# A load released by the first gather, GpSimd's layer-norm constants split and interleaved with its weight parts, and one VectorE subtraction held until the first gather is issued

## The chip, the cores and the metric

The kernel runs on the 8 cores of one Trainium2 chip. Each core computes one sequence of the batch on its own; nothing passes between cores. The time is the device time of the slowest core in microseconds (us). In the profile TensorE is PE (its weight loads PEld), VectorE is DVE, ScalarE is ACT, GpSimd is POOL and SyncE is SP; "SPq" is the issue of a transfer on SP's queue.

## The reference

One layer of a small language model, for 8 sequences of 512 tokens (512 features):

```
x   = emb_table[ids] * sqrt(128) + positions          # gather, 512 x 128 per sequence
x   = x.T ; xc = conv1d(x_pad, conv_w, 3 taps) + conv_b
h   = concat(x, spos0.T @ softmax(x), xc, spos1.T @ softmax(xc))   # 4 x 128 rows by 512; softmax over the rows
u   = layernorm(h)
a   = layernorm(u) * gamma + beta                     # the z of the kernel, then affine
q, k, v = a @ Wq, a @ Wk, a @ Wv
h2  = softmax(causal(q k.T / sqrt(512))) @ v @ Wo + u + ...   # residuals
out = h2 + int8_quantised_linear(layernorm(h2)) + bias
```

In float32 throughout, up to the int8 part. The kernel multiplies Wq Wk^T and Wv Wo together first ("qk" and "vo"), which depend on no token.

## The kernel before, in words

All 512 tokens of a sequence are held in four blocks of 128. Every float32 product is made of three passes: each operand is split into a high part (rounded to the format of TensorE's fast float32 mode) and a low part (operand minus high part), and hi*hi, hi*lo and lo*hi are summed. ACT and DVE make the high parts, DVE and POOL the low parts.

Each engine runs one program written out by hand; the order of the calls at the end of its block is its order of work, and semaphores tie the engines together. An engine that waits holds back all that stands behind it in its order.

- SP issues the loads. The first two and a half chunks of Wq and Wk, the positions and the small weights go out at once; then SP waits for the third gather (`gathered[2]`), and behind that wait stand the fourth chunk of Wq/Wk (`pair(raw_qk, wqk, 3, ...)`), the four chunks of Wv/Wo (`raw_vo`), gamma, beta, and the feed-forward weights with a wait of their own.
- POOL makes constants, issues four gathers of embedding rows (`gather`, L322: 128 rows each, token block by token block), then computes the low half of Wv for chunks 0 to 3 (`wv_lo_part`, L329), then the small layer-norm operations (`ln_constants`, L343 to L353) for three groups of token blocks: block 0, blocks 1 and 2, block 3. Seven operations make a group: two for the scale of z (`vz`, `scale_z`), five for the scale and bias of u (`ve`, `r1`, `scale_u`, `mr`, `bias_u`). Then come the four `residual` operations (L358).
- PE, after its warm-up, does qk (L715, L723, four chunks), with the token work between them, then the first half of vo (`vo_first(c, term)`, L731: chunk c, term 0 = hi*hi, 1 = hi*lo of Wo, 2 = lo of Wv * hi). Term 2 of chunk c waits for `wv_lo_part(c)`. Its order near the end of this stage is (2,0) (2,1) (3,0) (2,2), `tok_ext(1)`, (3,1), (3,2), `vo_chunk(0)`, `z_t(0)`, `vo_chunk(1)`, `z_t(1)`, `vo_chunk(2)`, `z_t(2)`, `vo_chunk(3)`, `v_tile(0)` (L769) and so on. `z_t(i)` transposes the normalised block i.
- ACT makes Wv/Wo high parts as the chunks land (L435), and between chunk 1 and chunk 2 the exponentials of the second softmax (`tok_exp_rows(1)`, L454) and the copy `tok_ext(0)` of block 1 of h.
- DVE, in the stretch that matters: row maximum (L993), statistics of h (L1014, L1018), low parts of Wo (`wo_lo_part`, L942), the second softmax (L998, L1000), low part of the selection (`tok_sel_lo(1)`), low parts of qk (L1035), the means of blocks 1 and 2 (`h_means(3, 1)`, `h_means(3, 2)`), then `normalise(i)` (L1023), which waits for the group's `scale_z`.

Of the kernel before, what the change touches and what calls it, by code (L numbers as in the profile page):

```python
# [19 lines left out]
ALU = mybir.AluOpType  # L20
# [4 lines left out]
P = 128  # L25
# [14 lines left out]
PT_BLOCKS = NT * (NT + 1) // 2  # L40

LN_GROUPS = (slice(0, 1), slice(1, 3), slice(3, 4))
LN_STEPS = 7
LATE = (0, 1, 2, 3)
LAST = LATE[-1]
WARM_UPS = 34
# [12 lines left out]
def program(nc, x_idx, emb, pos, conv_w, conv_b, spos, wqk, wvo, gamma, beta, ffn_w, ffn_b, out):  # L59
    with ExitStack() as ctx:  # L60
        def sb(name, shape, dt=F32):
            return ctx.enter_context(nc.sbuf_tensor(name, shape, dt))

        def sem(name):
            return ctx.enter_context(nc.semaphore(name))


        idx = sb("idx", [P, NT], I32)
        pos_sb = sb("pos_sb", [P, NT, E])
        ident = sb("ident", [P, P])  # L70
        ident_bf = sb("ident_bf", [P, P], BF16)
# [42 lines left out]

        st_h = sb("st_h", [P, NT, 6])
        mv_h = sb("mv_h", [P, NT, 2])
        ln = sb("ln", [P, LN_STEPS, NT])
        z = sb("z", [P, NT, T])
        zt = sb("zt", [P, 2, NT, P])
        zt_hi = sb("zt_hi", [P, NT, T], F32R)  # L120
# [19 lines left out]
        q_bf = sb("q_bf", [P, NT, T], BF16)  # L140
        q_t = sb("q_t", [P, NT, T], BF16)

        vz, scale_z, ve, r1, scale_u, mr, bias_u = (ln[:, i, :] for i in range(LN_STEPS))
        hsum, sqsum, fve, fr, amax, fxs, yguard, finv = (fsm[:, i, :] for i in range(8))

        acc = [ctx.enter_context(nc.psum_tensor(f"acc{i}", [P, T], F32)) for i in range(4)]
# [29 lines left out]

        wk_hi_ready = sem("wk_hi_ready")
        wk2_hi_ready = sem("wk2_hi_ready")
        wqk_hi_ready = sem("wqk_hi_ready")
        wk_lo_ready = sem("wk_lo_ready")  # L180
        wq_lo_ready = sem("wq_lo_ready")
        wvo_hi_ready = sem("wvo_hi_ready")
        wvo_lo_ready = sem("wvo_lo_ready")
        wo_lo_ready = sem("wo_lo_ready")
        qk_ps = sem("qk_ps")
        qk_hi_ready = sem("qk_hi_ready")
        qk_lo_ready = sem("qk_lo_ready")
# [24 lines left out]

        h_stats = sem("h_stats")
        h_moments = sem("h_moments")
        ln_step = sem("ln_step")
        z_ready = sem("z_ready")
        z_ps = sem("z_ps")
        zt_ready = sem("zt_ready")
# [38 lines left out]
        last_ready = sem("last_ready")  # L257
        passed = {nc.gpsimd: sem("pool_passed"), nc.vector: sem("dve_passed")}

        block = ctx.enter_context(nc.Block())  # L260

        def lone_wait(eng, semaphore, value):

            eng.wait_ge(semaphore, value)
            eng.sem_inc(passed[eng], 1)


        @block.sync
        def _(sp):
            def pair(dst, src, c, loaded):  # L270
                sp.dma_start(dst[:, c, :, :], src[c * P:(c + 1) * P, :, :]).then_inc(loaded[c], 16)

            sp.dma_start(raw_qk[:, 0, 0, :], wqk[0:P, 0, :]).then_inc(q0_loaded, 16)
            sp.dma_start(idx[:, :], x_idx).then_inc(idx_loaded, 16)
            sp.dma_start(raw_qk[:, 1, 0, :], wqk[P:2 * P, 0, :]).then_inc(q1_loaded, 16)
            sp.dma_start(raw_qk[:, 1, 1, :], wqk[P:2 * P, 1, :]).then_inc(qk_loaded[1], 16)
            sp.dma_start(raw_qk[:, 2, 0, :], wqk[2 * P:3 * P, 0, :]).then_inc(q2_loaded, 16)
            sp.dma_start(raw_qk[:, 2, 1, :], wqk[2 * P:3 * P, 1, :]).then_inc(qk_loaded[2], 16)
            sp.dma_start(pos_sb[:, :, :], pos.rearrange("(j p) e -> p j e", p=P)).then_inc(pos_loaded, 16)
            sp.dma_start(conv_f[:, :, :], conv_w).then_inc(conv_loaded, 16)  # L280
            sp.dma_start(conv_bias[:, :], conv_b.rearrange("(p a) -> p a", a=1)).then_inc(conv_loaded, 16)
            sp.dma_start(spos_f[:, :, :], spos).then_inc(conv_loaded, 16)
            sp.wait_ge(gathered[2], 16)
            pair(raw_qk, wqk, 3, qk_loaded)
            for c in range(NT):
                pair(raw_vo, wvo, c, vo_loaded)
            sp.dma_start(gam[:, :], gamma).then_inc(affine_loaded, 16)
            sp.dma_start(bet[:, :], beta).then_inc(affine_loaded, 16)
            sp.wait_ge(wk_lo_ready, NT)
            sp.wait_ge(wq_lo_ready, NT)  # L290
            sp.dma_start(raw_f[:, :, :], ffn_w.rearrange("(c p) n -> p c n", p=P)).then_inc(fw_loaded, 16)
            sp.dma_start(fb_bc[:, :], ffn_b.rearrange("(a n) -> a n", a=1).to_broadcast([P, T]))\
              .then_inc(fb_loaded, 16)
# [9 lines left out]
        def _(pool):  # L303
# [15 lines left out]
            def gather():  # L319
                for j in range(NT):  # L320
                    lone_wait(pool, idx_loaded, 16)
                    pool.indirect_dma_start(  # L322
                        xs[:, j, :], None, emb,
                        bass.IndirectOffsetOnAxis(ap=idx[:, j:j + 1].bitcast(U32), axis=0)).then_inc(gathered[j], 16)

            def wv_lo_part(c):

# [1 line left out]
                pool.tensor_tensor(wvo_lo[:, c, 0, :], raw_vo[:, c, 0, :], wvo_hi[:, c, 0, :].bitcast(F32),  # L329
                                   ALU.subtract).then_inc(wvo_lo_ready, 1)  # L330

            def ln_constants(g):

                rows = LN_GROUPS[g]
                n = g * LN_STEPS  # L340
                m, v = mv_h[:, rows, 0], mv_h[:, rows, 1]
                lone_wait(pool, h_moments, rows.stop)
                pool.tensor_scalar(vz[:, rows], v, 1.0 + EPS, EPS * EPS, ALU.mult, ALU.add).then_inc(ln_step, 1)  # L343
                pool.wait_ge(ln_step, n + 1)
                pool.tensor_tensor(scale_z[:, rows], vz[:, rows], minus_half[:, rows], ALU.pow).then_inc(ln_step, 1)
                pool.tensor_scalar(ve[:, rows], v, 1.0, EPS, ALU.mult, ALU.add).then_inc(ln_step, 1)
                pool.wait_ge(ln_step, n + 3)
                pool.tensor_tensor(r1[:, rows], ve[:, rows], minus_half[:, rows], ALU.pow).then_inc(ln_step, 1)
                pool.wait_ge(ln_step, n + 4)
                pool.tensor_scalar(scale_u[:, rows], r1[:, rows], 1.0, 1.0, ALU.mult, ALU.add).then_inc(ln_step, 1)  # L350
                pool.tensor_tensor(mr[:, rows], m, r1[:, rows], ALU.mult).then_inc(ln_step, 1)
                lone_wait(pool, ln_step, n + 6)
                pool.tensor_scalar(bias_u[:, rows], mr[:, rows], -1.0, 0.0, ALU.mult, ALU.add).then_inc(ln_step, 1)  # L353

            def residual(i):

# [46 lines left out]

            constants()
            gather()
            for c in range(NT):
                wv_lo_part(c)
            ln_constants(0)
            ln_constants(1)
            ln_constants(2)  # L410
            pool.wait_ge(ln_step, len(LN_GROUPS) * LN_STEPS)
            for i in range(NT):
                residual(i)
            ffn_weight_max()
# [219 lines left out]
        def _(pe):  # L634
# [90 lines left out]

            def vo_first(c, term):

                pe.wait_ge(*((wvo_hi_ready, c + 1), (wo_lo_ready, c + 1), (wvo_lo_ready, c + 1))[term])
                l, r = ((wvo_hi, wvo_hi), (wvo_hi, wvo_lo), (wvo_lo, wvo_hi))[term]
                for j in range(2):  # L730
                    ins = pe.matmul(vo_bank[j][:, :], l[:, c, 0, cols(j)], r[:, c, 1, :],  # L731
                                    start=(c == 0 and term == 0), stop=(c == NT - 1 and term == 2))
                    if c == NT - 1 and term == 2:
                        ins.then_inc(vo_ps, 1)
# [157 lines left out]
            vo_first(2, 1)  # L892
            vo_first(3, 0)
            vo_first(2, 2)
            tok_ext(1)
            vo_first(3, 1)
            vo_first(3, 2)
            vo_chunk(0)
            z_t(0)
# [40 lines left out]
        def _(dve):  # L940
            def sub(dst, full, hi):
                return dve.tensor_tensor(dst, full, hi.bitcast(F32), ALU.subtract)  # L942
# [28 lines left out]
            def wq_lo_part(c):  # L971
                dve.wait_ge(wqk_hi_ready, c + 1)
                sub(wqk_lo[:, c, 0, :], raw_qk[:, c, 0, :], wqk_hi[:, c, 0, :]).then_inc(wq_lo_ready, 1)

            def wo_lo_part(c):
                dve.wait_ge(wvo_hi_ready, c + 1)
                sub(wvo_lo[:, c, 1, :], raw_vo[:, c, 1, :], wvo_hi[:, c, 1, :]).then_inc(wo_lo_ready, 1)
# [41 lines left out]

            def normalise(i):  # L1020

                dve.wait_ge(ln_step, LN_STEPS * (0, 1, 1, 2)[i] + 2)
                dve.tensor_scalar(z[:, i, :], h[:, i, :], mv_h[:, i, 0:1], scale_z[:, i:i + 1],  # L1023
                                  ALU.subtract, ALU.mult).then_inc(z_ready, 1)

# [175 lines left out]
            constant_parts()  # L1201
            wk_hi(0)
            wk_lo_part(0)
            wq_lo_part(0)
            wk_hi(1)
            wk_lo_part(1)
# [17 lines left out]
            h_means(1, 0)  # L1224
            wo_lo_part(1)
            tok_softmax(1)
            wo_lo_part(2)
            h_statistics(3, 1)
            tok_sel_lo(1)
            wo_lo_part(3)  # L1230
            qk_lo_part(0)
            qk_lo_part(1)
            h_means(3, 1)
            h_means(3, 2)
            normalise(0)
            qk_lo_part(2)
            h_statistics(4, 3)
# [119 lines left out]
```

## Time and profile before

| what | before |
|---|---|
| time, median of 3 runs | 92.0 us (91.19, 92.0, 97.37) |
| time of the profiled execution | 91.01 us |
| span of its slowest core (core 0) | 89.2 us |
| spans of the eight cores | 86.7 to 89.2 us |
| busy, core 0 | PE 79.7, PEld 64.2, DVE 64.5, ACT 43.0, POOL 42.2 us |
| bytes moved by the transfers | 7.49 MB |

A span runs from the first to the last instruction of one core's program; the time of the execution is 1.8 us longer than the longest span. Busy time of PE counts each matmul's modelled length, and matmuls overlap, so the pitch between starts is the better measure of what one costs.

### The profile page before, as it was taken

The page shows a single profiled execution, that of the slowest core. Times are in us where ns is not written, and L with a number is a line of the kernel's source. Part 1 is how long each engine was busy: PE and PEld are TensorE (multiplying, and loading weights), DVE is VectorE, ACT ScalarE, POOL GpSimd, SP SyncE. Part 2 cuts the span into 40 slices and gives each one's busy share as a digit, 9 for nine tenths or more (in the row PEclk, how much of TensorE's full clock was granted, in tenths as well). Part 3 has the DMA queues.
Part 4 walks back from the last instruction along what each step waited for, and adds up shares of the span by engine and source line. Part 5 has one row for each costly group of instructions (what it writes and reads, how often), then busy time and mean ns, then how long its engine had stood idle before and what let it go on. Part 6 is the DMA issues. An engine that isn't in the chain of part 4 may idle for free.

```text
span 89.2 us, 1327 instructions; the slowest of 8 cores (86.7 to 89.2 us)
## 1 busy us (share of the span) xinstructions
PE 79.7 (89%) x452; PEld 64.2 (72%) x452; DVE 64.5 (72%) x128; ACT 43.0 (48%) x95; POOL 42.2 (47%) x70
## 2 busy tenths in 40 slices
PE   5995599999999798999999999999999999998700
PEld 5973587768865485878799979889999767864400
DVE  0270879899667778998999299868657737889860
ACT  4240322974989609776082202341268548558200
POOL 5057800002535778889900520029983602677850
PEclk9999999999999999999999999999999999999995
DMA  1899935999999200000000000000000000030045
GB/s 22 285 155 178 323 125 101 220 309 242 279 233 278 110 0 4 0 0 7 7 0 0 0 0 0 0 0 7 0 0 0 0 0 0 0 118 0 0 159 194
DMA packets 4502, 7.49 MB, mean 84 GB/s; under 512 B 976, under 2 KB 2000, under 8 KB 4496
## 3 DMA queue, kind: packets, MB, share of 16 engines
q1 hardware_dynamic: 3936, 6.63, 27.5%
q10 hardware_dynamic: 432, 0.52, 1.6%
q0 software_dynamic: 128, 0.26, 0.9%
q8 instruction: 3, 0.05, 0.2%
q14 instruction: 3, 0.02, 0.1%
HBM read 6.36 MB, written 1.05 MB: 83 GB/s over the span
## 4 chain that ended last, share of the span: by engine, by line
PE 52%; DMA 18%; POOL 8%; issue 7%; ACT 6%; DVE 4%; SPq 1%; DVEq 0%; POOLq 0%
PE acc L639 13%; PE acc L769 13%; DMA raw_vo<-in_wvo 9%; PE tr L795 6%; DMA xs<-in_emb,idx 5%; DMA idx<-in_x_idx 4%; PE acc L866 3%; PE acc L746 3%; PE tok L795 3%; POOL wvo_lo L329 3%; PE acc L822 3%; PE acc L814 3%; PE acc L815 3%; ACT wvo_hi L435 2%; PE tok L758 2%
## 5 line engine op out<-in xcount | busy, mean ns | idle before, releaser
L329 POOL TENSOR_TENSOR wvo_lo<-raw_vo,wvo_hi 128x512 fp32r<-128x512 f32 x4 | 5.2, 1296 | 14.3 <-DVE wvo_lo L942 14.3
L435 ACT ACTIVATE wqk_hi<-acc 128x512 fp32r<-128x512 f32 x8 | 4.8, 598 | 12.9 <-PE acc L639 6.5
L639 PE MATMUL acc<-zt_hi,qk_hi 128*128 128x256 f32 x32 | 9.2, 286 | 0.0
L639 PE MATMUL acc<-zt_hi,qk_lo 128*128 128x256 f32 x32 | 9.0, 281 | 0.0
L639 PE MATMUL acc<-zt_lo,qk_hi 128*128 128x256 f32 x32 | 9.0, 281 | 0.0
L942 DVE TENSOR_TENSOR wqk_lo<-acc,wqk_hi 128x512 fp32r<-128x512 f32 x8 | 5.3, 679 | 3.7 <-ACT wqk_hi L435 3.7
L498 ACT ACTIVATE zt<-tok,bet,gam 128x128 f32<-128x128 f32 x16 | 6.0, 462 | 2.9 <-PE tok L758 2.9
L322 POOL DMA_INDIRECT xs<-in_emb,idx x4 | 4.9, 1216 | 4.1 <-DMA idx<-in_x_idx 3.2
L435 ACT ACTIVATE wqk_hi<-raw_qk 128x512 fp32r<-128x512 f32 x5 | 3.1, 630 | 6.7 <-DMA raw_qk<-in_wqk 6.7
L769 PE MATMUL acc<-vo_hi,zt_hi 128*128 128x512 f32 x16 | 6.4, 399 | 0.0
L715 PE MATMUL acc<-wqk_hi 128*128 128x512 f32 x16 | 4.6, 409 | 2.0 <-DVE wqk_hi L965 1.9
L769 PE MATMUL acc<-vo_hi,zt_lo 128*128 128x512 f32 x16 | 6.3, 397 | 0.0
L769 PE MATMUL acc<-vo_lo,zt_hi 128*128 128x512 f32 x16 | 6.3, 396 | 0.0
L369 POOL TENSOR_SCALAR raw_qk<-raw_qk 128x512 f32<-128x512 f32 x4 | 2.5, 619 | 7.8 <-DVE raw_qk L1198 7.8
L639 PEld LDWEIGHTS acc<-zt_lo,qk_hi 128*128 128x128 f32 x32 | 6.0, 189 | 0.0
L639 PEld LDWEIGHTS acc<-zt_hi,qk_hi 128*128 128x128 f32 x32 | 6.0, 189 | 0.0
L639 PEld LDWEIGHTS acc<-zt_hi,qk_lo 128*128 128x128 f32 x32 | 6.0, 189 | 0.0
L942 DVE TENSOR_TENSOR wqk_lo<-raw_qk,wqk_hi 128x512 fp32r<-128x512 f32 x8 | 5.3, 689 | 0.1
L389 POOL TENSOR_TENSOR raw_qk<-raw_qk,fb_bc 128x512 f32<-128x512 f32 x4 | 5.1, 1280 | 0.4 <-DVE raw_vo L1087 0.4
L435 ACT ACTIVATE wvo_hi<-raw_vo 128x1024 fp32r<-128x1024 f32 x4 | 4.3, 1065 | 1.7 <-DMA raw_vo<-in_wvo 1.7
L715 PEld LDWEIGHTS acc<-wqk_hi 128*128 128x128 f32 x16 | 2.8, 188 | 3.1 <-issue 2.3
L378 POOL TENSOR_SCALAR fsm<-fsm 128x1 f32<-128x1 f32 x4 | 1.0, 254 | 7.9 <-ACT h L534 7.6
(187 smaller groups left out, 241.0 us busy)
## 6 DMA issues: line engine op xcount, KB each, us to landing
raw_vo<-in_wvo SPq DMA_DIRECT2D x4, 512.0 KB, 8.6
raw_qk<-in_wqk SPq DMA_DIRECT2D x5, 256.0 KB, 4.5
raw_qk<-in_ffn_w SPq DMA_DIRECT2D x1, 1024.0 KB, 9.4
out<-raw_vo SPq DMA_DIRECT2D x3, 256.0 KB, 2.2
raw_qk<-in_wqk SPq DMA_DIRECT2D x1, 512.0 KB, 5.0
raw_qk<-in_wqk ACTq DMA_DIRECT2D x1, 256.0 KB, 3.6
pos_sb<-in_pos SPq DMA_DIRECT2D x1, 256.0 KB
fb_bc<-in_ffn_b SPq DMA_DIRECT2D x1, 256.0 KB, 9.6
```

Of the source, the lines that this page charges most:

```text
L322: pool.indirect_dma_start(xs[:, j, :], None, emb, bass.IndirectOffsetOnAxis(ap=idx[:, j:j + 1].bitcast(U32), axis=0)).then_inc(gathered[j] ...
L329: pool.tensor_tensor(wvo_lo[:, c, 0, :], raw_vo[:, c, 0, :], wvo_hi[:, c, 0, :].bitcast(F32), ALU.subtract).then_inc(wvo_lo_ready, 1)
L389: pool.tensor_tensor(h2b[:, i, :], h2[:, i, :], fb_bc[:, :], ALU.add).then_inc(h2b_ready, 1)
L435: return act.activation(dst, src, ACT.Copy, **kw)
L498: ins = act.activation(zt[:, i % 2, c, :], z_bank[i % 2][:, cols(c)], ACT.Identity, bias=bet[:, c:c + 1], scale=gam[:, c:c + 1])
L639: ins = pe.matmul(out_ap, l, r, start=(n == 0), stop=(n == len(terms) - 1))
L715: pe.matmul(acc[j][:, :], l[:, c, 0, cols(j)], r[:, c, 1, :], start=(c == 0 and n == 0), stop=False)
L746: ins = pe.matmul(vo_bank[j][:, :], l[:, c, 0, cols(j)], r[:, c, 1, :], start=(c == 0 and n == 0), stop=(c == NT - 1 and n == 2))
L769: ins = pe.matmul(acc[i % 2][:, :], l[:, c, cols(i)], r[:, c, :], start=(c == 0 and n == 0), stop=(c == NT - 1 and n == 2))
L795: pe.matmul(s_bank[i][:, 0:w], l[:, c, cols(i)], r[:, c, 0:w], start=(c == 0 and t == 0), stop=False)
L814: pe.matmul(o_bank[i][:, :], pt_hi[:, PT_AT[i] + k, :], v_hi[:, k, :], start=(k == 0), stop=False)
L942: return dve.tensor_tensor(dst, full, hi.bitcast(F32), ALU.subtract)
```

## The change

SP waits for the first gather in place of the third. POOL sets a small tile (`issued`) behind the first gather's issue and raises `gather_issued`; DVE waits for that ahead of `wq_lo_part(0)`. The seven layer-norm operations of a group are split into `ln_for_z` (two) and `ln_for_u` (five) with a semaphore each, and POOL's order becomes: low part of Wv chunk 0, z of group 0, chunk 1, z of group 1, u of groups 0 and 1, chunk 3, z and u of group 2. The low part of Wv's chunk 2 goes to DVE (`wv2_lo_part`). DVE takes the statistics and means of blocks 1 and 2 earlier, and PE does `vo_first(3, 1)` ahead of `tok_ext(1)`.

```diff
-LN_STEPS = 7
+LN_ROWS = 7
+Z_STEPS = 2
+U_STEPS = 5
...
+        V_LOW = ((wvo_lo_ready, 1), (wvo_lo_ready, 2), (wv2_lo_ready, 1), (wvo_lo_ready, 3))
...
-            sp.wait_ge(gathered[2], 16)
+            sp.wait_ge(gathered[0], 16)
             pair(raw_qk, wqk, 3, qk_loaded)
...
                         bass.IndirectOffsetOnAxis(ap=idx[:, j:j + 1].bitcast(U32), axis=0)).then_inc(gathered[j], 16)
+                    if j == 0:
+                        pool.memset(issued[:, :], 0.0).then_inc(gather_issued, 1)
...
-            def ln_constants(g):
+            def ln_for_z(g):
                 rows = LN_GROUPS[g]
-                n = g * LN_STEPS
+                lone_wait(pool, h_moments, rows.stop)
+                pool.tensor_scalar(vz[:, rows], mv_h[:, rows, 1], 1.0 + EPS, EPS * EPS, ALU.mult, ALU.add)\
+                    .then_inc(ln_z_step, 1)
+                pool.wait_ge(ln_z_step, g * Z_STEPS + 1)
+                pool.tensor_tensor(scale_z[:, rows], vz[:, rows], minus_half[:, rows], ALU.pow).then_inc(ln_z_step, 1)
+
+            def ln_for_u(g):
+                rows = LN_GROUPS[g]
+                n = g * U_STEPS
                 m, v = mv_h[:, rows, 0], mv_h[:, rows, 1]
...
             constants()
             gather()
-            for c in range(NT):
-                wv_lo_part(c)
-            ln_constants(0)
-            ln_constants(1)
-            ln_constants(2)
-            pool.wait_ge(ln_step, len(LN_GROUPS) * LN_STEPS)
+            wv_lo_part(0)
+            ln_for_z(0)
+            wv_lo_part(1)
+            ln_for_z(1)
+            ln_for_u(0)
+            ln_for_u(1)
+            wv_lo_part(3)
+            ln_for_z(2)
+            ln_for_u(2)
+            pool.wait_ge(ln_u_step, len(LN_GROUPS) * U_STEPS)
...
-                pe.wait_ge(*((wvo_hi_ready, c + 1), (wo_lo_ready, c + 1), (wvo_lo_ready, c + 1))[term])
+                pe.wait_ge(*((wvo_hi_ready, c + 1), (wo_lo_ready, c + 1), V_LOW[c])[term])
...
             vo_first(2, 2)
+            vo_first(3, 1)
             tok_ext(1)
-            vo_first(3, 1)
             vo_first(3, 2)
...
+            def wv2_lo_part():
+                sub(wvo_lo[:, 2, 0, :], raw_vo[:, 2, 0, :], wvo_hi[:, 2, 0, :]).then_inc(wv2_lo_ready, 1)
...
-                dve.wait_ge(ln_step, LN_STEPS * (0, 1, 1, 2)[i] + 2)
+                dve.wait_ge(ln_z_step, Z_STEPS * ((0, 1, 1, 2)[i] + 1))
...
             wk_lo_part(0)
+            dve.wait_ge(gather_issued, 1)
             wq_lo_part(0)
...
             tok_softmax(1)
+            h_statistics(3, 1)
             wo_lo_part(2)
-            h_statistics(3, 1)
+            wv2_lo_part()
+            h_means(3, 1)
+            h_means(3, 2)
+            wo_lo_part(3)
             tok_sel_lo(1)
-            wo_lo_part(3)
             qk_lo_part(0)
             qk_lo_part(1)
-            h_means(3, 1)
-            h_means(3, 2)
             normalise(0)
```

## Rows read from the trace of the kernel before

**Rows 1.** Busy time by stretch, core 0: stretch, length, busy (count) per engine, PEclk

```profile
39.00:80.00 41.00, 41.00 (x256) 35.34 (x255) 31.70 (x57) 19.00 (x43) 19.01 (x27) 1.00 0.02 8
```

**Rows 2.** Timeline of PE, core 0: start, length, what, [idle before, releaser]

```profile
9.84 1.16 PE L715 MATMUL acc<-wqk_hi 128*128 128x512 f32 x4 [1.94 <-DVE wqk_hi L965]
...
12.66 1.07 PE L715 MATMUL acc<-wqk_hi 128*128 128x512 f32 x4
...
30.81 0.74 PE L731 MATMUL tr<-wvo_hi,wvo_lo 128*128 128x512 f32 x2 [0.54 <-POOL wvo_lo L329]
...
35.20 0.66 PE L758 MATMUL tok<-ident,z 128*128 128x128 f32 x4 [0.44 <-DVE z L1023]
```

**Rows 3.** Timeline of SP, POOL and DVE around the gathers, core 0

```profile
13.52 0.33 SPq L271 DMA_DIRECT2D raw_qk<-in_wqk  x1
...
5.46 1.80 POOL L322 DMA_INDIRECT xs<-in_emb,idx  x1 [3.17 <-DMA idx<-in_x_idx]
7.57 0.94 POOL L322 DMA_INDIRECT xs<-in_emb,idx  x1 [0.30 <-issue]
...
4.80 1.29 DVE L942 TENSOR_TENSOR wqk_lo<-raw_qk,wqk_hi 128x512 fp32r<-128x512 f32 x2
...
12.81 0.29 DVE L988 SCALAR_TENSOR_TENSOR xs<-xs,pos_sb 128x128 f32<-128x128 f32 x1 [0.37 <-DMA xs<-in_emb,idx]
```

**Rows 4.** Timeline of ACT, core 0, second chunk of Wv/Wo and second softmax

```profile
22.26 1.06 ACT L435 ACTIVATE wvo_hi<-raw_vo 128x1024 fp32r<-128x1024 f32 x1 [1.30 <-DMA raw_vo<-in_wvo]
23.23 0.32 ACT L454 ACTIVATE tok<-tok,nmx 128x128 f32<-128x128 f32 x1
```

**Rows 5.** Timeline of DVE, core 0, 21 to 31 us

```profile
21.60 0.69 DVE L993 TENSOR_REDUCE nmx<-tok 128x4 f32<-128x512 f32 x1
22.20 0.68 DVE L1014 BATCH_NORM_STATS2 st_h<-h 128x6 f32<-128x512 f32 x1
...
24.96 0.69 DVE L1000 TENSOR_TENSOR ex<-tok,ersum 128x512 f32<-128x512 f32 x1
...
30.51 0.24 DVE L1018 BATCH_NORM_AGGREGATE mv_h<-st_h 128x2 f32<-128x6 f32 x2
```

**Rows 6.** Timeline of POOL, core 0, last weight part and layer-norm operations

```profile
29.48 1.28 POOL L329 TENSOR_TENSOR wvo_lo<-raw_vo,wvo_hi 128x512 fp32r<-128x512 f32 x1 [1.23 <-DVE wvo_lo L942]
...
31.78 0.20 POOL L346 TENSOR_SCALAR ln<-mv_h 128x1 f32<-128x1 f32 x1
...
33.58 0.19 POOL L343 TENSOR_SCALAR ln<-mv_h 128x2 f32<-128x2 f32 x1
...
34.65 0.19 POOL L346 TENSOR_SCALAR ln<-mv_h 128x2 f32<-128x2 f32 x1
...
37.33 0.19 POOL L343 TENSOR_SCALAR ln<-mv_h 128x1 f32<-128x1 f32 x1
```

**Rows 7.** Span of core 1, and timelines of its ACT, DVE and PE

```profile
core 1: 88.9 us, clock 1.000
...
23.29 0.34 ACT L454 ACTIVATE tok<-tok,nmx 128x128 f32<-128x128 f32 x1 [0.42 <-DVE nmx L993]
...
25.05 0.69 DVE L1000 TENSOR_TENSOR ex<-tok,ersum 128x512 f32<-128x512 f32 x1
...
30.42 0.73 PE L731 MATMUL tr<-wvo_hi,wvo_lo 128*128 128x512 f32 x2
```

**Rows 8.** Busy time by stretch, behind the last matmul: core 4 (two), core 1

```profile
84.27:85.60 1.33, 0.00 (x0) 0.00 (x0) 1.19 (x4) 0.00 (x0) 1.16 (x1) 1.00 0.51 194
85.60:88.60 3.00, 0.00 (x0) 0.00 (x0) 0.00 (x0) 0.00 (x0) 0.00 (x0) 0.50 0.48 176
...
84.50:88.86 4.36, 0.00 (x1) 0.00 (x0) 1.21 (x4) 0.00 (x0) 1.16 (x1) 1.00 0.48 180
```

**Rows 9.** Timeline of PE, core 1, first and last of twelve matmuls of qk

```profile
6.04 2.05 PE L715 MATMUL acc<-wqk_hi 128*128 128x512 f32 x4 [1.19 <-ACT wqk_hi L435]
...
10.88 1.09 PE L715 MATMUL acc<-wqk_hi 128*128 128x512 f32 x4
```

More of the change, by code:

```diff
@@ L68, in program @@
         idx = sb("idx", [P, NT], I32)
+        issued = sb("issued", [P, 1])
         pos_sb = sb("pos_sb", [P, NT, E])
@@ L116, in program @@
         mv_h = sb("mv_h", [P, NT, 2])
-        ln = sb("ln", [P, LN_STEPS, NT])
+        ln = sb("ln", [P, LN_ROWS, NT])
         z = sb("z", [P, NT, T])
@@ L141, in program @@
         q_t = sb("q_t", [P, NT, T], BF16)
-        vz, scale_z, ve, r1, scale_u, mr, bias_u = (ln[:, i, :] for i in range(LN_STEPS))
+        vz, scale_z, ve, r1, scale_u, mr, bias_u = (ln[:, i, :] for i in range(LN_ROWS))
         hsum, sqsum, fve, fr, amax, fxs, yguard, finv = (fsm[:, i, :] for i in range(8))
@@ L178, in program @@
         wk2_hi_ready = sem("wk2_hi_ready")
+        gather_issued = sem("gather_issued")
         wqk_hi_ready = sem("wqk_hi_ready")
@@ L184, in program @@
         wo_lo_ready = sem("wo_lo_ready")
+        wv2_lo_ready = sem("wv2_lo_ready")
         qk_ps = sem("qk_ps")
@@ L214, in program @@
         h_moments = sem("h_moments")
-        ln_step = sem("ln_step")
+        ln_z_step = sem("ln_z_step")
+        ln_u_step = sem("ln_u_step")
         z_ready = sem("z_ready")
@@ L330, in wv_lo_part @@
                                    ALU.subtract).then_inc(wvo_lo_ready, 1)
-            def ln_constants(g):
+            def ln_for_z(g):
                 rows = LN_GROUPS[g]
-                n = g * LN_STEPS
-                m, v = mv_h[:, rows, 0], mv_h[:, rows, 1]
[L342 to L353, printed above, removed]
@@ new lines, in ln_for_z @@
+                lone_wait(pool, h_moments, rows.stop)
[6 more added lines that the diff above has]
+                n = g * U_STEPS
+                m, v = mv_h[:, rows, 0], mv_h[:, rows, 1]
+                pool.tensor_scalar(ve[:, rows], v, 1.0, EPS, ALU.mult, ALU.add).then_inc(ln_u_step, 1)
+                pool.wait_ge(ln_u_step, n + 1)
+                pool.tensor_tensor(r1[:, rows], ve[:, rows], minus_half[:, rows], ALU.pow).then_inc(ln_u_step, 1)
+                pool.wait_ge(ln_u_step, n + 2)
+                pool.tensor_scalar(scale_u[:, rows], r1[:, rows], 1.0, 1.0, ALU.mult, ALU.add).then_inc(ln_u_step, 1)
+                pool.tensor_tensor(mr[:, rows], m, r1[:, rows], ALU.mult).then_inc(ln_u_step, 1)
+                lone_wait(pool, ln_u_step, n + 4)
+                pool.tensor_scalar(bias_u[:, rows], mr[:, rows], -1.0, 0.0, ALU.mult, ALU.add).then_inc(ln_u_step, 1)
```

## The prediction

> **What bounds the kernel now.** I read the busy times by stretch first, then PE's timeline for its idle times, then the timelines of the engines that PE waits for, and last the same places on a second core. From 39 to 80 us PE is busy for all of 41 us [rows 1]; a microsecond won or lost there by DVE, ACT or POOL changes nothing, and one that PE loses before 39 us is not made up behind it. So only PE's waits ahead of `v_tile(0)` count. The three longest: 1.94 us at 9.84 for the second chunk of Wk, 0.54 us at 30.81 for POOL's low part of Wv chunk 3, and 0.44 us at 35.20 for z of block 1 [rows 2]. The change doesn't touch the first. It is aimed at the other two, at most 0.98 us, with some overlap losses of a tenth each around them that no row prices.
>
> **The load released earlier.** SP issues the fourth chunk of Wq/Wk at 13.52; DVE's first use of a gathered block, which waited for the first gather and no longer for an engine, is at 12.81 [rows 3]. The wait for gather 0 thus brings the load, and the four Wv/Wo chunks, gamma and beta queued behind it on SP, forward by about 0.71 us. The bounds are 0 (the gathers land together) and 1.6 (0.71 plus the 0.86 below). The load then competes with gathers 1 to 3, 64 KB each; I take nothing for that and put 0.5 us into the upper end.
>
> What it buys: ACT's high part of Wv/Wo chunk 1 at 22.26 waited 1.30 us for its transfer, and the exponentials start behind it at 23.23 [rows 4]. They also need DVE's maximum, ready at 21.60 + 0.69 = 22.29 [rows 5]. So they can start at 23.23 - 0.71 = 22.52: the full 0.71. On core 1 they start at 23.29 behind that maximum itself, not a transfer [rows 7]; there the gain is 0.
>
> **The hold on DVE.** Gather 0 takes POOL 1.80 us, the next 0.94; beside the first, DVE ran two subtractions from 4.80 to 6.09 [rows 3]. Holding the second until gather 0 is issued can save it 1.80 - 0.94 = 0.86 us, but the subtraction then lies beside gather 1 and can cost that as much; the memset adds about 0.1. I take 0 for gathers 1 to 3. Behind the held subtraction stand DVE's parts of chunk 1; they wait for a transfer anyway, and PE's first third-term product may start up to half a microsecond late, covered by its 1.94 us of idle before 9.84 [rows 2]. Where a core lacks that idle time, up to 0.5 us shows.
>
> **POOL's new order, which decides.** PE's last product of `vo_first` now waits for `wv_lo_part(3)`, and in front of that in POOL's queue stand `ln_for_z(1)`, `ln_for_u(0)` and `ln_for_u(1)`, the first of which waits for DVE's means of blocks 1 and 2. Behind the waiting matmul is all of PE's program.
>
> When the means come, core 0: the second softmax ends at 24.96 + 0.69 = 25.65 [rows 5], less 0.71 = 24.94. Then DVE does the statistics, the low part of Wo chunk 2 and the new low part of Wv chunk 2, each at a spacing of 0.60 (21.60 to 22.20), and two means, 0.24 [rows 5]: 24.94 + 1.80 + 0.24 = 26.98. The subtraction that DVE takes over is on this path, so I do not count its 0.60 again.
>
> What POOL then does, by start-to-start spacing [rows 6]: z of group 1, 33.58 to 34.65, 1.07; u of group 0, 31.78 to 33.58, 1.80; u of group 1, 34.65 to 37.33, 2.68, or 1.80 if it runs like group 0's; the weight part, 1.28. The nearest row for what is lost when DVE runs beside these operations is that 2.68 against 1.80, 0.88 us. DVE's subtraction for Wo chunk 3 and its `normalise` will lie beside this chain, so I charge 0.88 once; the bounds are 0 and twice that. With 0.1 us for the signals: 26.98 + 0.1 + 1.07 + 1.80 + 1.80 + 1.28 + 0.88 = 33.91. PE starts this product at 30.81 now, and was ready for it at 30.81 - 0.54 = 30.27 [rows 2]. It starts 3.1 us later, after a stall of some 3.6 us. The 0.44 us wait for z at 35.20 goes, since z of block 1 is ready long before PE gets there. Core 0: +3.1 - 0.44 = +2.66, span 89.2 + 2.66 = 91.9.
>
> Core 1: softmax end 25.05 + 0.69 = 25.74, no gain from the load, means at 27.78, weight part done at 27.78 + 6.93 = 34.71, against 30.42 now [rows 7]: +4.29 - 0.44 = +3.85, span 88.9 + 3.85 = 92.7. The slowest core is then 3.5 us longer than 89.2, and its stall is over 4 us.
>
> The Trainium skill (SBUF — State Buffer, "Who interferes with whom") says that VectorE and GpSimd share a pair of ports, that a VectorE instruction with two SBUF inputs excludes a GpSimd instruction that reads SBUF and the other way round, and that whichever starts first keeps the ports for its whole length. By that the weight part, once started, is not stretched and VectorE waits instead, so the charge of 0.88 would fall only on the short operations ahead of it; with 0.6 in its place the sum is 0.3 us less, which lies inside the range.
>
> **The clock.** A stall of this length is new in the middle of this kernel. Behind the last matmul, core 4's granted clock fell to 0.50 after 1.33 us without a matmul; core 1's held 1.00 for 4.36 us [rows 8]. The 1.94 us idle time at 9.84 passed without slow matmuls [rows 2]. So a stall of 3.6 to 4.3 us is longer than some cores need to fall to 1.2 GHz and shorter than the longest time that one held; with eight cores and the slowest one counting, I expect a fall to be in the result. Its price: after its early wait core 1's twelve matmuls of qk took from 6.04 to 10.88, 4.84 us [rows 9], the same twelve on core 0 from 9.84 to 12.66, 2.82 us [rows 2]: 2.0 us lost before the clock was up. Bounds are 0 (no fall) and 2.0; I take 1.7, since the fall can come early in the stall and part of the low time then passes in it.
>
> The Trainium skill (TensorE: Matmul & The Clock Gate, "Why this matters for your kernels") warns against idle gaps between bursts of matmuls, since a long enough gap puts the clock back to half. No row of before shows a fall between two matmuls in the middle of the kernel; by the rule the time is the forecast below, without it the first rival's.
>
> **Sum.** 91.0 (the profiled execution, 1.8 us over its span) + 3.5 + 1.7 = 96.2 us. The profiled execution lies 0.2 under the lowest and 1.0 under the median of the runs shown, 92.0.
>
> **The rivals.**
>
> 1. *The stall without a fall of the clock.* For: core 1's 4.36 us at 1.00 [rows 8]. Against: core 4, and eight cores to choose from. 91.0 + 3.5 = 94.5; without the charge of 0.88, 93.6.
>
> 2. *Not slower: the weight part comes in time.* Place: `wv_lo_part(3)`. It would have to be done by PE's 30.27, so the means would have to come by 30.27 - 6.0 = 24.2. Then both waits go and the time is 91.0 - 0.98 = 90.0; between 24.2 and 25.2 it is about level. Against: the exponentials cannot start before 22.29, and the means need the softmax, the statistics and two subtractions behind them. For: only that POOL's spans may shrink in another order, but five of six microseconds would have to go.
>
> 3. *The load is not earlier, or hurts.* If gather 0 lands with the others, or the load delays gathers 1 to 3 on a core where they come late, core 0 loses its 0.71 and a late core 0.5 more: 96.2 + 0.5 to 1.2, about 97.
>
> **How the numbers follow.** Forecast 0.60, rival 1 0.22, rival 2 0.08, rival 3 0.10. Two per cent is about what a measurement of this kernel can tell from no change, 1.8 us. The forecast and rival 3 are slower by more; of rival 1 I give 0.04 to "within 2%", for its low end; rival 2 is half within 2% and half faster or near it, so I give 0.03 to faster. Slower 0.86, same 0.11, faster 0.03. Range: from 93.3 (rival 1 without collisions, a little of the load's gain on every core) to 98.0 (both bounds of collision and clock, or rival 3).
>
> **What would show it.** In the changed kernel's profile: PE's L731 product waiting 3 us or more for POOL's `wvo_lo`, near 30 to 34 us; three runs of small operations on POOL between the means and that weight part; no wait for z at PE's second z transpose; a PEclk below 1.00 in a window that follows the stall, or matmuls at twice their pitch. The load shows in SP's L271 issue before 13 us. I am wrong if the weight part is done before PE asks for it, if the small operations take well under 4 us together, or if the clock holds on all eight cores, in that order of weight.

## The result and the profile after

| | before | after |
|---|---|---|
| median | 91.59 us (90.64 to 97.37, 4 runs) | 98.09 us (97.45 to 98.92, 4 runs) |
| profiled execution | 91.01 us | 98.92 us |
| spans of the cores, profiled execution | 86.7 to 89.2 us | 93.1 to 97.1 us |

The ratio is 1.0777 [1.049, 1.1064]: slower. Here and below a ratio leaves out executions whose slowest cores ran long at a lower clock or that lie over 1.5% above the kernel's fastest, and a median does not, so the two need not divide into each other. The forecast was 96.2 us with a top of 98.0; the measured median lies 1.9 above the one and 0.1 above the other.

From the page of the changed kernel (core 4, the slowest): its span, the granted clock in 40 slices, and the group of `vo_first` (busy, mean ns of one, idle time before it).

```profile
span 97.1 us, 1329 instructions; the slowest of 8 cores (93.1 to 97.1 us)
...
PEclk9999999669999998599999999999999999999998
...
L745 PE MATMUL tr<-wvo_hi,wvo_lo 128*128 128x512 f32 x8 | 3.1, 479 | 4.4 <-POOL wvo_lo L339 4.4
```

`vo_first` waited 4.4 us for POOL, where [rows 2] show 0.54, and the clock fell twice: in the eighth and ninth slice (17 to 22 us) and in the sixteenth and seventeenth (36 to 41 us). The second fall is on every core; the first, near 18 us, is on core 4 alone.

Core 1 is an ordinary core. Its PE timeline in the changed kernel (start, length, what, [idle before, releaser]):

```profile
29.52 0.39 PE L653 MATMUL tok<-sel_hi,spos_lo 128*128 128x512 f32 x1
34.73 1.22 PE L745 MATMUL tr<-wvo_hi,wvo_lo 128*128 128x512 f32 x2 [4.82 <-POOL wvo_lo L339]
...
40.40 0.60 PE L772 MATMUL tok<-ident,z 128*128 128x128 f32 x4
...
44.06 0.40 PE L783 MATMUL acc<-vo_hi,zt_hi 128*128 128x512 f32 x1
```

PE was done with what it could do at 29.9 and started the last product at 34.73, against 30.42 before [rows 7]. The transposes of z no longer wait [rows 2]. `v_tile(0)` starts at 44.06; from there to the end of the span it is 50.0 us, and on the cores of both kernels 50.0 to 50.5. All that was lost was lost ahead of `v_tile(0)`. The POOL timeline of core 1 shows what PE waited for:

```profile
27.92 0.43 POOL L346 TENSOR_SCALAR ln<-mv_h 128x2 f32<-128x2 f32 x1 [1.80 <-DVE mv_h L1035]
...
29.23 0.19 POOL L356 TENSOR_SCALAR ln<-mv_h 128x1 f32<-128x1 f32 x1
...
31.21 0.19 POOL L356 TENSOR_SCALAR ln<-mv_h 128x2 f32<-128x2 f32 x1
...
33.12 1.55 POOL L339 TENSOR_TENSOR wvo_lo<-raw_vo,wvo_hi 128x512 fp32r<-128x512 f32 x1
```

These are the three runs of small operations (z of group 1, u of group 0, u of group 1), then the weight part. Core 1 by stretch (length, then busy time and count of PE, PEld, DVE, ACT, POOL, then PEclk, DMA share, GB/s):

```profile
30.50:32.00 1.50, 0.00 (x0) 0.00 (x0) 1.35 (x5) 0.04 (x1) 1.14 (x5) 1.00 0.05 11
32.00:34.70 2.70, 0.00 (x0) 0.00 (x0) 1.56 (x4) 0.00 (x0) 2.40 (x5) 0.50 0.01 3
34.70:38.80 4.10, 4.07 (x11) 3.19 (x12) 0.00 (x0) 0.00 (x0) 3.40 (x9) 0.50 0.00 2
38.80:44.06 5.26, 5.26 (x30) 4.38 (x28) 3.23 (x6) 4.37 (x11) 0.89 (x2) 1.00 0.00 0
```

The clock fell to 1.2 GHz inside the stall and stayed there for 4.1 us of work behind it: 11 matmuls in that stretch, 30 in the next of 5.26 us.

On core 4 something else came first. Its timelines of SP, POOL, DVE and PE, in this order:

```profile
11.53 0.33 SPq L279 DMA_DIRECT2D raw_qk<-in_wqk  x1
...
11.54 0.94 POOL L330 DMA_INDIRECT xs<-in_emb,idx  x1 [0.30 <-issue]
...
12.90 0.29 DVE L1005 SCALAR_TENSOR_TENSOR xs<-xs,pos_sb 128x128 f32<-128x128 f32 x1 [0.30 <-DMA xs<-in_emb,idx]
17.41 0.29 DVE L1005 SCALAR_TENSOR_TENSOR xs<-xs,pos_sb 128x128 f32<-128x128 f32 x1 [4.22 <-DMA xs<-in_emb,idx]
...
17.76 0.47 PE L670 MATMUL tr<-ident,xs 128*128 128x128 f32 x1 [2.87 <-DVE xs L1005]
...
38.10 1.19 PE L745 MATMUL tr<-wvo_hi,wvo_lo 128*128 128x512 f32 x2 [4.42 <-POOL wvo_lo L339]
```

SP issued the released load in the same moment in which POOL began to issue the fourth gather. The fourth block of tokens came 4.5 us behind the third, PE stood for 2.87 us, and all of the first chain moved back: the restart is at 38.10, where the other seven cores have 33.4 to 35.2.

### The profile page after: what moved, and what is told of

It reads as the page before. It is cut to its first block, busy times and chain, and to the rows that moved or that the text cites. A ratio compares the mean times of both kernels' runs of the same rounds, so it can differ in the third digit from the quotient of the medians.

```text
span 97.1 us, 1329 instructions; the slowest of 8 cores (93.1 to 97.1 us)
## 1 busy us (share of the span) xinstructions
PE 81.5 (84%) x452; PEld 66.6 (69%) x452; DVE 65.7 (68%) x129; ACT 42.8 (44%) x95; POOL 40.4 (42%) x70
## 4 chain that ended last, share of the span: by engine, by line
PE 58%; DMA 11%; POOL 9%; issue 7%; DVE 6%; ACT 5%; SPq 0%; DVEq 0%; POOLq 0%; ACTq 0%
PE acc L653 12%; PE acc L783 12%; PE acc L760 7%; DMA xs<-in_emb,idx 6%; PE tr L809 5%; DMA idx<-in_x_idx 5%; POOL xs L330 3%; PE tok L691 3%; PE acc L880 3%; PE tok L809 3%; PE acc L836 2%; PE acc L828 2%; PE acc L829 2%; PE tok L772 2%; POOL wvo_lo L339 2%
## 5 line engine op out<-in xcount | busy, mean ns | idle before, releaser
L339 POOL TENSOR_TENSOR wvo_lo<-raw_vo,wvo_hi 128x512 fp32r<-128x512 f32 x3 | 4.1, 1381 | 13.5 <-DVE wvo_lo L956 13.5
L1045 DVE CAST zt_hi<-zt 128x512 fp32r<-128x512 f32 x4 | 2.2, 544 | 7.1 <-ACT zt L512 7.1
L745 PE MATMUL tr<-wvo_hi,wvo_lo 128*128 128x512 f32 x8 | 3.1, 479 | 4.4 <-POOL wvo_lo L339 4.4
L368 POOL TENSOR_SCALAR h<-h,ln 128x512 f32<-128x512 f32 x4 | 3.0, 766 | 6.2 <-DVE z L1040 6.1
```

## The experiments

**Theory:** the loss is POOL's order, in which five plus five small operations for u stand ahead of `wv_lo_part(3)`, and the fall of the clock that follows the stall. **Rival theories:** the early load or the hold pays part of it; the stall costs without the clock.

### The one call moved, and the load put back

e1_wv3_first, the changed kernel with `wv_lo_part(3)` ahead of the u operations:

```diff
             ln_for_z(1)
+            wv_lo_part(3)
             ln_for_u(0)
             ln_for_u(1)
-            wv_lo_part(3)
```

> The changed kernel with one move on POOL: the low part of Wv chunk 3 ahead of the u operations of groups 0 and 1. Theory A (PE's stall of 4.7 us for that weight part, and the fall of the clock that it brings, are the loss): the weight part is done near 29.5 us, PE waits under 0.5 us for it, the granted clock stays at 1.00 between 20 and 80 us on the cores whose fourth gather comes in time, and the slowest core loses 4.7 to 5.0 of stall and up to 2.6 of low clock less: 98.1 - 7 = about 91 us. Theory B (the early load delays the fourth gather on some core and that sets the slowest core): a core with a gather wait of several us stays, 94 to 95 us.

e2_load_third, the changed kernel with the load behind the third gather again:

```diff
-            sp.wait_ge(gathered[0], 16)
+            sp.wait_ge(gathered[2], 16)
```

> The changed kernel with SP waiting for the third gather again. Theory A: the stall of 4.7 us and two low stretches of the clock stay; only the excess of a late core goes, 96 to 97.5 us. Theory B: the slowest core's excess over the other cores (97.1 against a median of 94.4 in the changed kernel's profile) was the gather wait, so no core waits more than 1 us for a gather and the time falls by 2 to 3 us, to about 95.5.

e4_wv3_load_third, both edits:

> Both mends together: the low part of Wv chunk 3 ahead of the u operations, and SP waiting for the third gather. Theory A and B together say that nothing of the loss is left: no stall over 0.7 us after 10 us on any core and no wait for z of block 1, so 0 to 1 us under the kernel before, 90.5 to 91.5 us. If the loss had another cause (the hold on VectorE, or the subtraction it took over): 92.5 us or more.

| | median us | ratio to before |
|---|---|---|
| e1, weight part first | 90.21 (89.88 to 90.55) | 0.9869 [0.9812, 0.9926] |
| e2, load behind the third gather | 96.48 (96.27 to 96.82) | 1.0569 [1.0508, 1.063] |
| e4, both | 90.31 (90.04 to 90.43) | 0.9882 [0.9832, 0.9932] |

PE's timeline of e1, core 1:

```profile
29.31 0.73 PE L745 MATMUL tr<-wvo_hi,wvo_lo 128*128 128x512 f32 x2 [0.28 <-POOL wvo_lo L339]
...
36.75 0.40 PE L783 MATMUL acc<-vo_hi,zt_hi 128*128 128x512 f32 x1
```

The restart is 5.4 us earlier than in the changed kernel, and restart to `v_tile(0)` takes 7.44 us against 9.33. With that one call moved the loss is gone, with the early load (e1) and without it (e4, against e2). The rest of the change, with that call in place, comes out 1.2 to 1.3% below before; the intervals lie under 1, but the difference is under the 2% that counts as faster. e2, with the stall left in and the load put back, is 1.6 us under the changed kernel's 98.09: the load has a part in the loss. In e1 the early load still strikes: on cores 5 and 6 the fourth block came 2.4 and some 3 us behind the third, and core 6 has the longest span, 88.7 us.

### What the clock costs

e3_filled, the changed kernel, and e9_filled_load_third, the same on e2, with matmuls in the stall whose result nothing reads:

```diff
+            def fill(count):
+                for _ in range(count):
+                    pe.matmul(tok[1][:, :], wvo_hi[:, 0, 0, 0:P], wvo_hi[:, 0, 1, :], start=True, stop=True)
...
             tok_ext(1)
+            fill(20)
             vo_first(3, 2)
```

> The changed kernel with 20 added matmuls of 128x512 (0.23 us each, 4.6 us) on PE ahead of the product that waits, into a bank that is free then; the stall is filled and not shortened. Theory A: the clock no longer falls near 33 us and the low stretch of 3.4 to 6.8 us after the stall, which cost 1.7 to 2.6 us, goes: 95.5 to 96.5 us, matmuls of the second half of vo at 0.23 us pitch and not 0.43. If the low clock cost nothing beyond the stall: 98 us as before.

> The kernel with SP on the third gather and the stall left in (96.5 us in the run before), plus the 20 added matmuls of 128x512 that fill the stall. No core has a late gather now, so the difference is the clock alone. If the low stretches of 3.4 and 6.8 us behind the stall cost what they slow down (PE at half pitch until the clock is up), the slowest core gains 1.7 to 2.6 us: 94 to 94.8 us, granted clock 1.00 on all cores until the end. If the low clock were hidden by other waits: 96 us or more.

e3: 96.36 us (95.14 to 98.73), ratio 1.0448 [1.0371, 1.0526]. No clock fell behind the stall. Six spans are 91.4 to 92.9; cores 5 and 6 are at 95.0 and 95.2, and on them the fourth gathered block came 4.6 and 3.9 us behind the third (in use at 17.85 and 16.68). So e3 mixed the two causes, and e9 was run without the early load: 95.48 us (95.08 to 96.46), 1.0478 [1.0401, 1.0554]; it ran on another chip than e2. Spans by die, e2 first, then e9:

```profile
die 0 (median of its cores): 94.4 us, clock 0.963
die 1 (median of its cores): 93.4 us, clock 0.970
```

```profile
die 0 (median of its cores): 92.0 us, clock 0.992
die 1 (median of its cores): 92.1 us, clock 0.994
```

And e9's PE timeline, then a stretch by busy time, both core 0:

```profile
30.08 4.73 PE L752 MATMUL tok<-wvo_hi 128*128 128x512 f32 x20
34.66 0.62 PE L745 MATMUL tr<-wvo_hi,wvo_lo 128*128 128x512 f32 x2
```

```profile
35.00:42.00 7.00, 7.00 (x39) 5.79 (x38) 3.27 (x6) 4.41 (x11) 3.31 (x7) 1.00 0.00 1
```

The restart is as late as in e2 and the clock is full. From restart to `v_tile(0)` every core of e9 takes 7.3 to 7.5 us, the cores of e2 9.0 to 10.1. That the clock has a price apart from the wait is shown: 1.6 to 2.7 us on a core. Less of it reaches the time: a middle core gains 1.3 to 2.4 us, the slowest 1.3 (94.8 to 93.5), the median 1.0, against the 1.7 to 2.6 I expected. Core 3, the slowest of e9, restarts at 35.94, 0.5 us later than any core of e2.

e8_u1_late, on e2, with only u of group 0 ahead of the weight part:

```diff
             ln_for_u(0)
+            wv_lo_part(3)
             ln_for_u(1)
-            wv_lo_part(3)
```

> SP on the third gather, and of the two runs of u operations only group 0's stands ahead of the low part of Wv chunk 3; group 1's follows it. Theory A (the stall is the sum of what stands ahead): PE's wait shrinks by one run of u operations, 1.8 us, from 4.6 to 4.9 down to 2.7 to 3.1 us; without a fall of the clock that is about 92.3 to 92.9 us, with a fall on the slowest core 94 to 95. If the wait hung on something else in that chain (VectorE's means, the ports): it stays over 4 us and the time over 95.5.

93.52 us (93.36 to 94.26), 1.0257 [1.0192, 1.0322]. The wait is 2.1 to 2.5 us and not 2.7 to 3.1, and the clock fell on four cores (0, 1, 3, 7) and not on the other four. PE timelines of e8, core 0 and then core 2:

```profile
32.16 0.73 PE L745 MATMUL tr<-wvo_hi,wvo_lo 128*128 128x512 f32 x2 [2.12 <-POOL wvo_lo L339]
...
41.18 0.39 PE L783 MATMUL acc<-vo_hi,zt_hi 128*128 128x512 f32 x1
...
31.51 0.73 PE L745 MATMUL tr<-wvo_hi,wvo_lo 128*128 128x512 f32 x2 [2.12 <-POOL wvo_lo L339]
...
38.95 0.40 PE L783 MATMUL acc<-vo_hi,zt_hi 128*128 128x512 f32 x1
```

The same wait, 9.02 us to `v_tile(0)` with the fall and 7.44 without: 1.6 us. Neither of my two expectations fitted whole: the wait was shorter than both said, and the time came out between the two cases.

### What the load costs

e5_load_alone, the kernel before with the early load alone:

```diff
-            sp.wait_ge(gathered[2], 16)
+            sp.wait_ge(gathered[0], 16)
```

> The kernel before with only SP's wait changed to the first gather. If the earlier load alone pays (0.26 to 1.8 us earlier by core): PE's wait of 0.5 us for chunk 3 shrinks, 0.3 to 0.7 us faster than before. If it delays the fourth gather: a core with a wait of 1 us or more for its fourth block, and level or slower, up to 2.5 us.

91.91 us (90.4 to 98.16), ratio 0.9973 [0.993, 1.0015]: no difference. But in its profile core 2 is at 90.8 us, the others at 88.0 to 89.1, and its fourth block came 4.6 us behind the third (on cores 1 and 6 2.9 and 3.2). And two of its thirteen executions (96.25, 96.44), which the ratio leaves out, have a single core at 94.4 and 94.6 and no other above 89.5; in the 23 executions of the kernel before beside it no lone core is above 91.2. Of these two only spans are known.

e13_changed is the changed kernel again, e14_load_fourth, on the same chip, the changed kernel with the load behind the fourth gather:

```diff
-            sp.wait_ge(gathered[0], 16)
+            sp.wait_ge(gathered[3], 16)
```

> The changed kernel itself, beside the next one on the same chip. If the early load is the part of the loss that the sum left out: 97.5 to 98.5 us, 1 us or more above the kernel with the load behind the fourth gather, and in the profile at least one core whose fourth gathered block is used over 2 us after the third. If it is not: 96 to 97 us, level with that kernel.

> The changed kernel with SP waiting for the fourth gather: no byte of the load can stand ahead of a gather. Stall and low clock stay. If the early load is the rest of the loss: 96.2 to 97.0 us, fourth block used at most 1.7 us after the third on every core. If the load's earlier start is worth more than the gathers' delay: slower than the changed kernel.

e13: 98.35 us (96.71 to 99.27), 1.0609 [1.0546, 1.0672]. e14: 97.6 us (96.7 to 98.31), 1.0634 [1.0577, 1.0691]. By the ratios there is no difference; by the medians over all executions it is 0.75 us, less than the 1 us expected, and e14 is above the 96.2 to 97.0 expected of it. Three of e13's six executions (99.27, 99.16, 99.08) each have a single core at 97.3 to 97.5 us and no other above 95.8; none of e14's six has a core above 96.5. The one of the three that was profiled, core 1's POOL, SP and DVE:

```profile
11.66 0.94 POOL L330 DMA_INDIRECT xs<-in_emb,idx  x1 [0.27 <-issue]
...
12.13 0.33 SPq L279 DMA_DIRECT2D raw_qk<-in_wqk  x1
...
17.47 0.29 DVE L1005 SCALAR_TENSOR_TENSOR xs<-xs,pos_sb 128x128 f32<-128x128 f32 x1 [4.02 <-DMA xs<-in_emb,idx]
```

and e14's core 4, whose fourth block is the latest there:

```profile
11.47 1.39 POOL L330 DMA_INDIRECT xs<-in_emb,idx  x1 [0.30 <-issue]
...
14.44 0.33 SPq L279 DMA_DIRECT2D raw_qk<-in_wqk  x1
...
14.44 0.29 DVE L1005 SCALAR_TENSOR_TENSOR xs<-xs,pos_sb 128x128 f32<-128x128 f32 x1 [1.04 <-DMA xs<-in_emb,idx]
```

On both cores the fourth gather was issued at about 11.5; with the load half a microsecond behind it the block came at 17.47, without the load at 14.44. For the other two long executions of e13 only spans are known, so the same cause is likely there and not shown.

e14 does not only take the collision away. Its load is also later, and on core 4, its slowest, that shows: ACT, then DVE behind it, wait for a chunk of Wv/Wo.

```profile
21.86 2.24 ACT L449 ACTIVATE wvo_hi<-raw_vo 128x1024 fp32r<-128x1024 f32 x2 [1.06 <-DMA raw_vo<-in_wvo]
...
22.95 0.69 DVE L956 TENSOR_TENSOR wvo_lo<-raw_vo,wvo_hi 128x512 fp32r<-128x512 f32 x1 [1.11 <-ACT wvo_hi L449]
```

The row maximum and the second softmax stand behind this subtraction in DVE's order. So the 0.75 us sets the collision against a late load and is not the collision's price alone.

e12_load_at_once, the kernel before with no wait ahead of the load at all:

```diff
-            sp.wait_ge(gathered[2], 16)
```

> The kernel before without SP's wait for a gather: the fourth chunk of Wq/Wk and all of Wv/Wo (2.5 MB) are issued straight behind the small weights, ahead of every gather. If a load that stands ahead of a gather delays it (the cause put down for the fourth gather of the changed kernel), all four gathers land microseconds late on most cores: gathered blocks used 2 to 6 us later than the 12.8 to 13.7 us of before, PE waiting for them at its first token transposes, 94 to 98 us. If gathers and loads only share the bandwidth packet by packet: a delay under 1 us and 91 to 92 us.

97.01 us (96.17 to 103.78), 1.0543 [1.0454, 1.0633]. The blocks were used between 13.3 and 19.6 us, those of core 6 at 14.73, 16.59, 17.98 and 19.47, and the clock fell near 18 to 20 us on every core. The wait that the change loosened was there for a reason, and without it the loss is 5.4%.

e10_nohold is e1 without the hold (the first three lines below), e11_two_waits is e10 with a second wait of SP's:

```diff
-                    if j == 0:
-                        pool.memset(issued[:, :], 0.0).then_inc(gather_issued, 1)
...
-            dve.wait_ge(gather_issued, 1)
...
             pair(raw_qk, wqk, 3, qk_loaded)
+            sp.wait_ge(gathered[NT - 1], 16)
             for c in range(NT):
                 pair(raw_vo, wvo, c, vo_loaded)
```

> Weight part of chunk 3 first, SP on the first gather, no hold. If the early load is harmless once POOL's order is mended: within 0.3 us of the same kernel with SP on the third gather (e7_split_alone). If the early load delays the fourth gather on some core in most executions: 0.5 to 2.5 us slower than that one, with a core whose fourth gathered block is used 1 us or more after the third.

> e10_nohold with a second wait on SP: the fourth chunk of Wq/Wk (512 KB) behind the first gather, Wv/Wo behind the fourth. If it is the load's bytes ahead of the fourth gather that delay it, at most 512 KB can be ahead: the fourth gathered block is used at most 2 us after the third on any core and no execution is several us off, 90.0 to 90.7 us. If the order of these transfers doesn't matter: spread and time as e10_nohold, 91.0.

e10: 90.96 us (89.92 to 97.32), 0.9932 [0.989, 0.9975]; that is 0.5 us over the same kernel with the load behind the third gather (e7 below, 90.43), and in its profile one core's fourth block came 2.8 us behind the third. e11: 92.05 us (90.28 to 98.14), 0.9874 [0.9796, 0.9951]; on cores 0, 4 and 7 the fourth block still came 2.3 to 2.6 us behind the third, more than the 2 expected, with a single chunk of 512 KB ahead of it. So the size of what is queued is not all of it. Placing the load against the gathers is more to the point. I set the issue of the load against the start of the fourth gather's issue on every core of every profile:

| load's issue after the fourth gather's | cores | fourth block behind the third |
|---|---|---|
| load waits for the first gather, 0 to 1.20 us after | 20 | 2.3 to 4.6 us on 19, 0.4 on one |
| load waits for the first gather, 1.27 us and more | 36 | 0.2 to 1.1 us |
| load waits for the third or fourth gather, 1.25 us and more | 64 | 0.2 to 1.7 us |

(56 cores of seven kernels, 64 of eight.) The fourth gather's own issue was as late as 11.94 us among the 64, and as late as 11.97 among the 20, so a late gather alone does not make a late block. Why the packets of the gather wait for those of the load, and not the other way round, no run here separates.

### What the hold does

e6_hold_alone is the kernel before with these lines added (and the tile and semaphore for them), e7_split_alone is e4 with them taken away:

```diff
+                    if j == 0:
+                        pool.memset(issued[:, :], 0.0).then_inc(gather_issued, 1)
...
             wk_lo_part(0)
+            dve.wait_ge(gather_issued, 1)
             wq_lo_part(0)
```

> The kernel before with only the hold: POOL's small tile behind the first gather and VectorE's wait for it. The first gather takes 1.29 in place of 1.80 us and the second 1.37 in place of 0.94, so the last is issued within 0.2 us of before; PE gets a wait of up to 0.83 us near 8 us that is covered where the next chunk's transfer is late. Level with before, or up to 0.8 us slower; faster only if the earlier first gather lands the others earlier.

> Weight part of chunk 3 first, SP on the third gather, and no hold: VectorE's first low part of Wq runs as before, POOL sets no tile. What is left of the change is the earlier operations for z and VectorE's share. If the hold costs on balance (PE's new wait of 0.83 us near 8 us for that low part on most cores, and the second gather at 1.37 in place of 0.94 us): 89.6 to 90.2 us, a few tenths under the 90.3 with the hold. If the hold gains on balance (first gather 1.29 in place of 1.80 us): 90.5 to 91.

e6: 91.39 us (90.92 to 93.18), 1.0005 [0.9972, 1.0037]. e7: 90.43 us (89.62 to 91.13), 0.9892 [0.983, 0.9954], like e4. Timelines of e6, core 2, POOL and then PE:

```profile
6.26 1.29 POOL L324 DMA_INDIRECT xs<-in_emb,idx  x1 [3.97 <-DMA idx<-in_x_idx]
7.87 1.36 POOL L324 DMA_INDIRECT xs<-in_emb,idx  x1 [0.19 <-issue]
...
8.46 1.20 PE L719 MATMUL acc<-wqk_hi,wqk_lo 128*128 128x512 f32 x4 [0.67 <-DVE wqk_lo L946]
```

Gather 0's issue fell from 1.80 to 1.29 us and gather 1's rose from 0.94 to 1.36 [rows 3]; PE waits 0.67 us for the held subtraction, which the total does not show. Net nothing.

## Why the prediction was right or wrong

**The POOL chain** was right. On core 1 the restart was forecast at 34.71 and came at 34.73: z from 27.92 to 29.23 (1.31), u of group 0 to 31.21 (1.98), u of group 1 to 33.12 (1.91), weight part and restart to 34.73 (1.61). Each is 0.1 to 0.3 over its price, 0.86 together: the 0.88 charged once, spread over four. That the total agrees to 0.02 is luck, as the charge was one row with bounds of 0 and twice its size. The wait for z went, as forecast.

**The fall of the clock** was right as a step and a little small in price. It fell on all eight cores. Restart to `v_tile(0)`, less the 7.44 us at full clock, gives 1.4 us (core 2) to 2.6 (core 6), 2.0 in the mean, against 1.7 with a bound of 2.0; four cores are above that bound. The bound came from one early stretch of one core [rows 9], and one instance is no bound. What a core pays depends on when the fall comes: on core 2 the granted clock was low from about 34.8 to 38.2, on core 6 from about 33.0 to 40.0, with restarts at 35.12 and 34.34. The Trainium skill (TensorE: Matmul & The Clock Gate, "Why this matters for your kernels") warns of such gaps; the trace agrees here, with one core that stood apart: in e13 core 0 waited 3.22 us for POOL at 33.16, its clock stayed at 1.00, and its span was 90.7 us. That is rival 1's step, a stall without a fall, on one core. Its PE timeline and a stretch behind it:

```profile
33.16 0.73 PE L745 MATMUL tr<-wvo_hi,wvo_lo 128*128 128x512 f32 x2 [3.22 <-POOL wvo_lo L339]
```

```profile
33.00:41.00 8.00, 7.84 (x40) 6.50 (x41) 4.48 (x8) 4.68 (x12) 4.80 (x11) 1.00 0.01 2
```

**The load is the step that failed.** "The load then competes with gathers 1 to 3, 64 KB each; I take nothing for that and put 0.5 us into the upper end." The load did come earlier (12.31 on core 0, 13.52 before [rows 3]), but the 0.71 us it was to bring did not show. On core 0 the fourth block was in use at 15.58, not 13.74, the means were done at 28.23, not 26.98, and the restart was at 35.24, not 33.91. On core 4 the restart was 3.39 us behind the 34.71 forecast for the slowest core. That makes the 2.7 us by which core 4's 97.1 us exceeds the forecast span of 94.4 (92.7 + 1.7): +3.39, less 0.14 for the clock (1.56 against 1.7), less 0.56 in small differences behind the restart (0.20 from there to `v_tile(0)` at full clock, 0.36 from `v_tile(0)` to the end). The five cores whose fourth block was in time have spans of 93.1 to 94.4; with the 1.8 us around the span the longest of them gives 96.2, the forecast. That it agrees so closely is luck: this is core 6, where a restart 0.4 us early and 0.5 us less behind it offset a clock that cost 0.9 more than the 1.7. Rival 3 named this mechanism, at 0.5 to 1.2 us and a chance of 0.10; it was to be priced at about 3 us of the span on the core that it strikes. Of the median it is 0.75 us by e13 against e14, which has a late load instead, and 1.6 by the first result against e2; the share stays open between these.

The early load need not be the whole difference. e2, with the load where it was, is at 96.48, but e14, on another chip, at 97.6: its slowest core has no late gather, a restart at 35.87 (1.16 later than forecast, with the wait of 1.11 for the late load on the way) and 2.3 us for the clock. The slowest of eight cores can take the upper end of both terms, and I had priced the terms on two cores.

The rows that would have told it were in the trace of before, here core 1's POOL and SP:

```profile
11.79 0.94 POOL L322 DMA_INDIRECT xs<-in_emb,idx  x1 [0.27 <-issue]
...
13.12 0.33 SPq L271 DMA_DIRECT2D raw_qk<-in_wqk  x1
```

The fourth gathers begin to be issued at 10.03 to 11.79 us over the cores, and the load follows at 12.35 to 13.52, 1.33 us behind on core 1. Moving it 0.7 us forward puts it within 1.2 us of the gather on such cores.

**The hold** at nothing was right, with both halves as argued and about half as large as the 0.86 named: 0.51 us saved on the first gather, 0.42 given back on the second. **Rival 2** (in time, not slower) fell: on core 1 the means came at 27.7 and not at 24.2.

**Ports.** The prediction weighed the Trainium skill (SBUF — State Buffer, "Who interferes with whom"): of two instructions of VectorE and GpSimd that need the shared ports, the one that starts first keeps them for its whole length. Timelines of core 0: the changed kernel's DVE and POOL, then e1's POOL and DVE.

```profile
30.52 0.53 DVE L1040 TENSOR_SCALAR z<-h,mv_h,ln 128x512 f32<-128x512 f32 x1
...
33.07 0.99 DVE L1040 TENSOR_SCALAR z<-h,mv_h,ln 128x512 f32<-128x512 f32 x2
...
33.63 1.55 POOL L339 TENSOR_TENSOR wvo_lo<-raw_vo,wvo_hi 128x512 fp32r<-128x512 f32 x1
```

```profile
28.06 1.28 POOL L339 TENSOR_TENSOR wvo_lo<-raw_vo,wvo_hi 128x512 fp32r<-128x512 f32 x1
...
28.96 0.67 DVE L1040 TENSOR_SCALAR z<-h,mv_h,ln 128x512 f32<-128x512 f32 x1
```

Where `normalise` was running first, the weight part's record is 0.27 us longer; where the weight part was first, `normalise` is 0.14 longer. The trace agrees with the rule on which of the two is stretched; that the later one stands still for all of the overlap (0.43 and 0.38 us by these rows) it does not show. My conclusion, that the weight part would not be stretched and the charge of 0.88 could be 0.6, did not hold, since DVE was first.

## What to carry to other kernels

In a hand-written order, put the one operation that a busy engine will wait for ahead of the small ones that nobody waits for yet, and cost a run of tiny dependent operations by start-to-start spacing: ten of them took 3.9 us here, against 1.55 for the 512-wide operation behind them. Before a wait ahead of a load is loosened, compare on every core the time of its issue with that of the last small transfer that must come first; one core of eight that is late sets the time. A stall of some 4.5 us in the middle cost its length here and, on all but one core of the changed kernel's two profiles, 1.4 to 2.6 us of low clock behind it.

## What the runs showed that was not expected

- A gather's block was in use 2.4 us after the start of its issue at best; with the load issued within 1.2 us behind it, 3.8 to 5.9 us after on 19 of 20 cores.
- A wait of 2.1 to 2.5 us lowered the clock on four cores of eight (e8); one of 3.22 us left it up on one core (e13), and one of 3.22 and 3.23 lowered it on core 6 of e14 and of e2; 4.4 us or more lowered it on every core of the changed kernel's first profile.
- A subtraction on DVE beside the issue of a gather on POOL made that issue 0.4 to 0.5 us longer (1.80 against 1.29, 1.36 against 0.94).
